# Second retention: where the scatters of the last two sequences stand in GpSimd's queue

**Trace summary.** The page is one execution under the profiler, slowest core; times in us unless marked ns, Lnnn a source line. Parts: engine busy times, 40 slices in busy tenths (PEclk is TensorE's granted clock), DMA queues, the critical chain, the costliest instruction groups (busy, mean ns, idle before and its releaser), DMA issues.

```text
span 1289.0 us, 31451 instructions
## 1 busy us (share of the span) xinstructions
PE 1120.7 (87%) x10358; PEld 1002.8 (78%) x10358; DVE 903.3 (70%) x2596; ACT 739.0 (57%) x1969; POOL 734.3 (57%) x903
## 2 busy tenths in 40 slices
PE   6999999995079999918999999986899999999990
PEld 5888888874079999905776777765799999999990
DVE  4798889984367777616788888884676666666773
ACT  2344544432167777624576777754466666666874
POOL 0257877776627777730157666755744444454665
PEclk9999999996579999958999999996899999999995
DMA  8212112111233333241232211111221112213435
GB/s 240 71 43 76 49 45 73 38 34 34 67 106 104 107 106 103 80 144 65 83 104 88 63 50 61 33 47 38 80 74 57 57 53 57 59 53 115 144 122 169
DMA packets 75471, 102.84 MB, mean 80 GB/s; under 512 B 15154, under 2 KB 51506, under 8 KB 74866
## 3 DMA queue, kind: packets, MB, share of 16 engines
q1 hardware_dynamic: 49586, 60.96, 16.5%
q0 software_dynamic: 17280, 35.69, 8.2%
q10 hardware_dynamic: 8448, 4.20, 1.1%
HBM read 60.93 MB, written 44.11 MB: 81 GB/s over the span
## 4 chain that ended last, share of the span: by engine, by line
PE 33%; DVE 9%; POOL 4%; issue 4%; ACT 3%; DMA 3%; ACTq 0%; SPq 0%; DVEq 0%; POOLq 0%
PE banks L2155 15%; PE banks L2174 9%; DVE b_sT L1921 2%; DMA scattered<-b_r_x,b_r_idx 2%; PE banks L2139 1%; ACT b_cn_sq L279 1%; DVE b_cr L1320 1%; ACT b_r_x L294 1%; POOL b_cn_rstd L288 1%; POOL scattered L468 1%; POOL b_n_rstd L288 1%; DVE b_cr L1334 1%; PE banks L2211 1%; PE banks L2083 1%; PE banks L347 1%
## 5 line engine op out<-in xcount | busy, mean ns | idle before, releaser
L1665 POOL DMA_INDIRECT expert_out<-e_ysb,b_e_idx x142 | 159.7, 1125 | 158.2 <-ACT e_ysb L1780 131.4
L1108 POOL DMA_INDIRECT expert_out<-e_ysb,e_idx x142 | 139.0, 979 | 70.3 <-issue 37.3
L2155 PE MATMUL banks<-b_e_x_hi,e_w_hi 128*128 128x256 f32 x568 | 168.5, 297 | 3.8 <-ACT e_sgl L1770 2.2
L2155 PE MATMUL banks<-b_e_x_hi,e_w_lo 128*128 128x256 f32 x568 | 161.1, 284 | 0.0
L468 POOL DMA_INDIRECT scattered<-a_r_x,a_r_idx x128 | 130.1, 1016 | 36.2 <-issue 36.2
L2174 PE MATMUL banks<-w_dn,e_h 128*128 x1136 | 138.3, 275 | 2.2 <-DVE e_h L1967 1.6
L1967 DVE TENSOR_TENSOR e_h<-banks,e_sgl 128x512 f32<-128x512 f32 x142 | 97.5, 691 | 56.1 <-PE banks L2155 52.8
L2174 PEld LDWEIGHTS banks<-w_dn,e_h 128*128 128x128 f32 x1136 | 132.6, 192 | 2.9 <-issue 2.8
L1770 ACT ACTIVATE e_sgl<-banks 128x512 f32<-128x512 f32 x142 | 85.1, 600 | 79.3 <-DVE e_h L1967 46.7
L468 POOL DMA_INDIRECT scattered<-b_r_x,b_r_idx x112 | 111.0, 991 | 31.0 <-issue 31.0
L1955 DVE TENSOR_TENSOR e_w_lo<-w_gu,e_w_hi 128x1024 fp32r<-128x1024 f32 x71 | 87.0, 1225 | 56.2 <-ACT e_w_hi L1759 56.2
(11 more groups left out here) (337 smaller groups left out, 3288.2 us busy)
## 6 DMA issues: line engine op xcount, KB each, us to landing
e_xg<-scattered SPq DMA_DIRECT2D x71, 130.0 KB
b_e_xg<-scattered SPq DMA_DIRECT2D x71, 130.0 KB, 2.1
b_cy<-expert_out SPq DMA_DIRECT2D x32, 256.0 KB, 3.3
f_y<-expert_out SPq DMA_DIRECT2D x32, 256.0 KB, 3.4
a_xT<-in_x_T SPq DMA_DIRECT2D x16, 256.0 KB, 2.7
out<-f_x ACTq DMA_DIRECT2D x16, 256.0 KB, 2.6
expert_out<-e_ysb,e_idx POOLq DMA_INDIRECT x142
expert_out<-e_ysb,b_e_idx POOLq DMA_INDIRECT x142
```

The source lines that it names most:

```text
L1108: nc.gpsimd.indirect_dma_start(out=expert_out, out_offset=bass.IndirectOffsetOnAxis(ap=idx[d.slot][:, i:i + 1], axis=0), in_=ysb[d.slot][: ...
L1665: nc.gpsimd.indirect_dma_start(out=expert_out, out_offset=bass.IndirectOffsetOnAxis(ap=idx[n % 4][:, i:i + 1], axis=0), in_=ysb[n % 4][:, ...
L2155: mm = nc.tensor.matmul(bank_of(c, j)[:, i * ROWS:(i + 1) * ROWS], w_[c % RING][:, g, f:f + P], x_[c % RING][:], start=(m == 0), stop=(m = ...
```

**Timings so far.**

- time, median of 3: 1300.98 us (1292.97 to 1301.72)
- time of the profiled execution: 1290.77 us
- its span in the trace: 1289.0 us
- mean granted TensorE clock: 0.933
- busy: PE, DVE, ACT, POOL: 1120.7, 903.3, 739.0, 734.3 us
- indirect DMAs of scatters in the second layer (L468): x128, from 653.0 to 930.5 us
- indirect DMAs of result stores in the second layer (L1665): x142, from 931.8 to 1266.2 us

**Task.**

```python
    x = _layernorm(x + _L0_attn_ref(x, ...), axis=-1)
    x = _layernorm(x + _L0_ffn_ref(x, ...), axis=-1)
    x = _layernorm(x + _L1_attn_ref(x, ...), axis=-1)
    x = _layernorm(x + _L1_ffn_ref(x, L1_ffn_Wg, L1_ffn_W1, L1_ffn_W3, L1_ffn_W2), axis=-1)
    return x

def _L1_ffn_ref(x, Wg, W1, W3, W2):          # x (16, 512, 128), E = 8, F = 512, TOP_K = 2
    logits = xf @ Wg
    top_v, top_i = jax.lax.top_k(logits, TOP_K)
    top_w = jax.nn.softmax(top_v, axis=-1)
    h1 = jnp.einsum('nd,edf->enf', xf, W1)
    h3 = jnp.einsum('nd,edf->enf', xf, W3)
    y = jnp.einsum('enf,efd->end', jax.nn.silu(h1) * h3, W2)
    ...                                      # the rows of the two chosen experts, weighted and summed
```

**Modification.** In steps 21 and 22 GpSimd sends no scatters any more. In the loop of units it sends one scatter behind each unit from `u = LATE_FROM = 5` to `u = 20`, thus behind the stores of tiles 0 to 15: first the eight of sequence 14, then the eight of sequence 15. The small marker instructions of `wait_apart` that stand ahead of a run of scatters are not issued for these.

```diff
+            def scatter_one(self, pool, t, j):
+
+                if j == 0:
+                    pool.wait_ge(self.idx_there, t.n + 1)
+                    pool.wait_ge(self.copied, t.n + 1)
+                    pool.wait_ge(self.places, TOPK * t.n + TOPK)
+                nc.gpsimd.indirect_dma_start(
+                    out=scattered[0:E * REGION, :],
+                    out_offset=bass.IndirectOffsetOnAxis(ap=self.rows_at(t)[:, j:j + 1], axis=0),
+                    in_=self.copy_of(j // CH, t)[:, j % CH, :], in_offset=None).then_inc(self.sent[t.odd], 16)
...
+                LATE_FROM = ALONE + 2
...
+                    def late_scatter(u):
+
+                        k = u - LATE_FROM
+                        if 0 <= k < 2 * TOPK * CH:
+                            t = turn((SEQS - 2 + k // (TOPK * CH)) // 2, k // (TOPK * CH), 0, SEQS, 2)
+                            router.scatter_one(pool, t, k % (TOPK * CH))
...
                             for q in range(4):
-                                if e:
+                                if e and e.n < SEQS - 2:
                                     router.scatter_pair(pool, e, q)
...
                     for u in range(ALONE, STEPS + DRAIN):
                         unit(u)
+                        late_scatter(u)
                         if u in CLOSING:
                             closing(CLOSING[u])
```

**Effect.** New time over old: 1.0036, so close to no change.

The changed kernel takes 1302.99 us (median of 42 runs), the kernel before 1299.65 us in the same rounds; the ratio is 1.0036, with a 95% interval of 1.002 to 1.0053. So it is slower by 0.36%, some 4.7 us (the two medians, each taken by itself, are 3.3 us apart; the ratio compares the kernels within rounds), within 1% but clear of noise. The profiled execution shows a larger difference: its span is 1311.0 us at a mean granted clock of 0.918, against 1289.0 us at 0.933. These 22 us have to be taken apart first.

What follows compares the result with a forecast made beforehand. TensorE, not GpSimd, was taken to bound the kernel where the change acts. A gain of 0 to 1 us and scatters held by slack summed to 0, within a microsecond or two: 1299 us, between 1290 and 1306 us.

Steps and rivals of the forecast that it cites:

- GpSimd doesn't bound the tile loop: Expert loop: TensorE is busy 13.55 of 15 us during the old scatters and 40 of 40 us from 960 on.
- an earlier first store gains nothing: Tile 0: its store can start about 7 us earlier, but result buffers are four deep; gain on the path 0 to 1 us.
- The slack of each tile holds one scatter more: Sixteen tiles: one added scatter of 1.26 us each; two stores and a scatter take 3.8 of a tile's 4.88 us.
- VectorE isn't slowed: Tile loop: VectorE's largest operation takes 1226 ns beside dense scatters or far from them, so longer overlap shouldn't slow it.
- The strongest way to be slower: Tile loop: DMA or port contention adds each scatter's length, 20 us, about 1320 us; slower by over 1% got chance 0.05.
- The drain at the end is untouched. Sum: 0: End of the program: no change there; all terms together give 0, within a microsecond or two.
- The range of 1290 to 1306 us and "within 1%": Whole kernel: time expected around 1299 us; chance 0.90 for within 1%, 0.05 each for faster or slower by over 1%.
- The rival, TensorE's clock: Whole kernel, raised after the measurement: the changed kernel gets less clock, by 0.003 or more, and its drain varies; no chance given.

**Why the prediction was right about the loop and wrong about the end.**

The main cause: the changed kernel is 0.36% slower (1302.99 us against 1299.65, ratio 1.0036, interval 1.002 to 1.0053) because GpSimd's last instruction, the drain that closes the program, takes 9.711 us where it took 3.507 us. A drain is an instruction that waits for what its own engine has outstanding. It starts 4.2 to 4.3 us before ScalarE is done, in both kernels, so up to 4.2 us of it are hidden; before, all of it was, now 5.5 us stick out at the very end. 5.5 us are 0.42%, inside the measured interval.

- GpSimd doesn't bound the tile loop, and an earlier first store gains nothing: right. From the weight cast of tile 0 to that of tile 70 both kernels take 366.0 us in one profile, and 366.9 and 366.8 us in another. The first store came 6 us earlier (7 were forecast), and nothing followed from it.
- The slack of each tile holds one scatter more: right. GpSimd still waits 1.0 us a tile for ScalarE with two stores and a scatter in it, and TensorE is busy 40 of 40 us.
- VectorE isn't slowed: right, 1225 ns for its weight split beside the late scatters, 1226 ns before.
- The strongest way to be slower, each scatter holding the chain up by its whole 1.26 us, 20 us in all: it did not happen.
- "The drain at the end is untouched. Sum: 0": this is the step that failed, a term put at nothing without a reason; measured, it is 5.5 us. It meant the last tiles and norms, which indeed run as before; but the program ends only when every engine has run its last instruction, and I took an end that had 0.7 us to spare on GpSimd for one that could not move. The trace before had the row: a drain of 3.5 us, over 0.7 us ahead of ScalarE's last step. That it would grow could not be read there, but that it had only 0.7 us of room could.
- The range of 1290 to 1306 us and "within 1%" hold the measured time, but only because they were wide for the spread of the runs; the sum itself, 0 "within a microsecond or two", is missed by a loss of 4.7 us.

That the drain is the cause is shown in three ways. It belongs to the program, not to the execution: 9711 ns in both profiles of the changed kernel, 3507 and 3504 ns in those of the kernel before. The time goes with it over kernels that have the same tile loop (366.0 to 366.9 us from tile 0 to tile 70): with the sixteen scatters behind the stores of tiles 0 and 8 in two runs of eight, the drain was 2.0 us and the ratio to before 0.999; with only eight of them sent singly 2.2 us and 0.9977; with twelve 1.5 us and 1.0015; with the same sixteen a tile later 9.6 us and 1.0042; with the changed kernel itself once more 9.7 us and 1.0047. (An interval of these is about plus or minus 0.003; the kernel before against itself gave 1.0005. So each ratio alone is weak.) The point that fits least is the changed kernel with one more drain in the middle of the loop: its last drain is 6.4 us and sticks out by 2.2 us, which would be 1.0017, and the ratio was 1.0044, with an interval of 1.0009 to 1.008 that holds both. And the work of the drain can be moved: with one more drain in the gap before the last norms, GpSimd spent 9.0 us there behind the last store, the last drain was 0.7 us (of which 0.65 us overlap the norm instruction ahead of it), the program ended with ScalarE, and the ratio was 1.0019 (0.9992 to 1.0047), since some 3 us of the added drain delayed what stands behind it.

The rival, TensorE's clock, explains why the two profiled spans differ by 22 us and not by 5: the profile after ran at 0.90 from 650 to 800, before anything that was changed, where the profile before ran at 1.00, and arrived at tile 0 15.5 us later. It doesn't explain the ratio. The mean clock over the executions is 0.925 to 0.926 for the changed kernel and 0.927 to 0.929 for the kernel before, too close to decide by itself, but time and clock are on record for each execution. A straight line through 85 executions of the kernel before falls by 1.12 us for each 0.001 of clock. The 44 executions of the changed kernel lie 3.6 us above this line, with a standard error of 0.2, and 10 more of it 3.3 us above, where groups of the kernel before by chip lie between -0.5 and 0.7 us. That is what the drain alone gives: 5.5 us more at the end, where the granted clock is 0.5 (1.2 GHz), lower the mean clock by 0.0018, for which the line allows 2.0 of the 5.5 us, and 3.5 us are left. The three variants with a short last drain lie at -1.1 us (two late runs of eight), 0.1 (eight sent singly) and 1.2 (twelve), the same sixteen a tile later at 2.3 us, the kernels with an added drain at 0.6 (middle of the loop) and 1.8 us (ahead of the last norms); with 10 executions each and standard errors up to 0.6 us they agree with their last drains, but not closely.

The Trainium skill, in "VectorE: DVE Perf Modes", section "The DRAIN you can't avoid", says that the drains which the runtime puts around a kernel are constant, about 12 ns, on all five engines. The drain here closes the kernel's own block and may be another kind. It isn't constant and isn't the same on all engines in these traces: 8 ns on ScalarE, 122 ns on SyncE, 515 ns on VectorE, and 0.7 to 9.7 us on GpSimd, by the DMAs that stand before it.

What stays open is why the order of GpSimd's DMAs sets the length as it does. It isn't the number of DMAs (270 indirect ones in the second layer in all of them), nor that scatters stand behind the first stores, nor the two marker instructions that the change dropped (both also hold with two late runs of eight, where the drain was short). It isn't an amount that grows evenly with the single scatters either: 3.5, 2.2, 1.5 and 9.7 us for 0, 8, 12 and 16 of them. Two readings are left that no run tells apart: a threshold in the number of scatters sent singly, above twelve, or one in how late the last scatter goes. Where the drain was short it stood behind tile 11 or an earlier one, where it was long behind tile 15 or 16. Sixteen scatters sent singly among fewer stores, or two late runs of eight with the second behind tile 15, would tell. The three short drains that fall by 0.16 us for each single scatter, and the 0.16 us less when all sixteen come one tile later, look like something counted down and then paid in a lump of nearly 9 us, but no run shows the mechanism, and an order that avoids it can't be derived from these runs.

**What to carry to other kernels.**

When work moves between places on one engine's queue, look also at the instructions that close the program on every engine, and at how much room the one that isn't last has: an end "untouched" in its work may still move. With GpSimd issuing many indirect DMAs, read its last drain from the rows of the closing line in each variant; it repeated to a few nanoseconds here, so one profile decided what dozens of timed runs showed only as a third of a per cent. Time and clock of each execution, set on one line, tell a loss at the same clock from an execution that merely got less of it. And before two profiled spans are compared, subtract what stands ahead of the change: 15.5 of the 22 us here arose ahead of the change, at a granted clock of 0.90 against 1.00.

**What the runs showed of the hardware.**

- The length of GpSimd's drain belongs to the program: 3507 and 3504 ns in two executions whose spans were 1289.0 and 1291.7 us, 9711 and 9711 ns in two of 1311.0 and 1303.7 us. The drain that closes the first layer's experts took 2832 ns in all ten profiles.
- It depends strongly and not monotonically on how the same 270 indirect DMAs are ordered (1.5 to 9.7 us). With no DMA since the previous drain it is 0.7 us, nearly all of it under GpSimd's last instruction.
- The work it pays isn't done while GpSimd idles: 9.0 us were left when the drain followed the last store at once, 9.1 us when it stood 18 us behind it.
- A drain of 10.3 us on GpSimd in the middle of the saturated loop cost nothing there (its first 2.4 us ran beside a store): 366.0 us from tile 0 to tile 70, as without it. That fits result buffers four deep, at 4.87 us a tile.
- In the steady tile loop GpSimd's second store of a tile takes 1.36 us, the first and the scatter behind them 0.96 us.
